# The edge pass of a graph network layer: group steps, an identity product for gathered rows, and VectorE constants in PSUM

## What was changed

The pass is regrouped from steps of pairs to steps of single groups, with four gather buffers of one group each where there were two of a pair (the same size in all). The product of TensorE leaves its banks open (`stop=False`), and two products with an f32 identity, 512 columns wide, add the gathered rows of each group in PSUM; VectorE's addition of them goes, and ScalarE squares and VectorE scales straight from `pre_ps`. The bias row `lnb` and the `iota` row of the one-hot comparison are copied once to PSUM, and VectorE reads them there. The edge counts are made by a weight of one column instead of 128, and enter the message product as a second, one-row product with the bias `l2_b`, so that VectorE adds to `acc` once per group instead of twice. The sums of all groups share one PSUM bank.

```diff
+RING = 4
+HEAD, DRAIN = 4, 2
...
-        win_sum = sb("win_sum", [P, 2, WIN])
-        gath = sb("gath", [P, 2, 2, GT, FEAT])
+        win_sum = sb("win_sum", [P, 2, 2 * WIN])
+        gath = sb("gath", [P, RING, GT, FEAT])
         onehot = sb("onehot", [P, 4, GT, WIN])
         edge_t = sb("edge_t", [P, 2, GROUP])
         win_q = sb("win_q", [P, 2, FEAT])
-        z = sb("z", [P, 2, 2, GT, FEAT])
-        ssum = sb("ssum", [P, 2, 2 * GT])
-        nt = sb("nt", [P, 3, 2 * GT])
+        z = sb("z", [P, 2, GT, FEAT])
+        ssum = sb("ssum", [P, 2, GT])
+        nt = sb("nt", [P, 2, 3, GT])
...
+        sums_ps, counts_ps, msg_ps = agg_ps[:, 0, 0:WIN], agg_ps[0:1, 0, WIN:2 * WIN], agg_ps[:, 0, 2 * WIN:3 * WIN]
+        iota, lnb_ps = agg_ps[:, 1, 0:WIN], agg_ps[:, 1, P:P + FEAT]
...
+        def ring_gathered(g, slot):
+
+            return 16 * HALF * ((g - slot) // RING + 1) if isinstance(g, int) else HALF * 4 * (g - slot) + 16 * HALF
+
+        def over_groups(eng, step):
+
+            for k in range(HEAD):
+                step(k, k % RING, k // 2)
+            with eng.Fori(0, (GROUPS - HEAD) // RING - 1) as i:
+                for j in range(RING):
+                    step(RING * i + (HEAD + j), j, 2 * i + (HEAD + j) // 2)
+            for k in range(GROUPS - RING, GROUPS + DRAIN):
+                step(k, k % RING, k // 2)
...
         def pass_gpsimd(pool):
+            def step(k, slot, p):
+                if not is_group(k):
+                    return
+                if slot % 2 == 0:
+                    pool.wait_ge(src_in[slot // 2], slot_loaded(p, slot // 2))
+
+                if later(k, RING):
+                    pool.wait_ge(gath_added, 2 * k - 6)
+
+                pool.sem_inc(gather_turn, 1)
+                for t in range(GT):
+                    at = slot % 2 * GT + t
+                    pool.indirect_dma_start(
+                        out=gath[:, slot, t, :], out_offset=None, in_=p_table,
+                        in_offset=bass.IndirectOffsetOnAxis(
+                            ap=src_s[:, slot // 2, at:at + 1].bitcast(U32), axis=0),
+                    ).then_inc(gathered[slot][t // HALF], 16)
+            over_groups(pool, step)
...
         def pass_vector(dve):
-            def one_hot(g, slot, reused):
-
-
-                if reused:
+            def one_hot(g, slot):
+
+                if later(g, RING):
                     dve.wait_ge(agg_ready, g - 3)
                 nc.vector.tensor_tensor(
                     onehot[:, slot, :, :],
-                    iota[:, :].unsqueeze(1).to_broadcast([P, GT, WIN]),
+                    iota.unsqueeze(1).to_broadcast([P, GT, WIN]),
                     rel[:, bass.ds(g * GT, GT)].unsqueeze(2).to_broadcast([P, GT, WIN]),
                     ALU.is_equal).then_inc(s_ready, 1)
 
-            def window_start(g):
-                return dve.value_load(base[0:1, bass.ds(g, 1)], min_val=0, max_val=NODES)
-
-            def add_count_term(g, h, start):
-
+            def add_messages(g):
+
+                start = dve.value_load(base[0:1, bass.ds(g, 1)], min_val=0, max_val=NODES)
                 dve.wait_ge(msg_ready, g + 1)
 
-                if not (isinstance(g, int) and g == 0):
-                    dve.wait_ge(agg_added, 2 * g)
+                if later(g, 1):
+                    dve.wait_ge(agg_added, g)
                 window = acc[:, bass.ds(start, WIN)]
-                nc.vector.scalar_tensor_tensor(window, agg_ps[:, h, WIN:2 * WIN], cols[:, 5:6], window,
-                                               ALU.mult, ALU.add).then_inc(agg_added, 1)
-
-            def add_messages(g, h, start):
-
-                dve.wait_ge(agg_added, 2 * g + 1)
-                window = acc[:, bass.ds(start, WIN)]
-                nc.vector.tensor_tensor(window, window, msg_ps(h), ALU.add).then_inc(agg_added, 1)
-
-            def add_sums(g, h):
-                start = window_start(g)
-                add_count_term(g, h, start)
-                add_messages(g, h, start)
-
-            def add_gathered(p, par, h, warm):
-
-                g = 2 * p + h
-                dve.wait_ge(pre_ready, g + 1)
-
-                if warm:
-                    dve.wait_ge(gelu_ready, 2 * g - 6)
-                for a in range(2):
-                    t = slice(a * HALF, (a + 1) * HALF)
-                    dve.wait_ge(gathered[par][h][a], HALF * slot_loaded(p, par))
+                nc.vector.tensor_tensor(window, window, msg_ps, ALU.add).then_inc(agg_added, 1)
...
+            def normalise(g, h):
+
+                dve.wait_ge(nt_step, NT_STEPS * g + NT_STEPS)
+
+                if later(g, 2):
+                    dve.wait_ge(gelu_ready, 2 * g - 2)
+                for t in range(GT):
+                    ins = nc.vector.scalar_tensor_tensor(
+                        z[:, h, t, :], pre_ps[:, h, t * FEAT:(t + 1) * FEAT], nt[:, h, 1, t:t + 1],
+                        lng_b[:, :], ALU.mult, ALU.mult)
+                    if t % HALF == HALF - 1:
+                        ins.then_inc(norm_step, 1)
+                for b in range(2):
+                    dve.wait_ge(norm_step, 2 * g + b + 1)
+                    t = slice(b * HALF, (b + 1) * HALF)
                     nc.vector.tensor_tensor(
-                        z[:, par, h, t, :],
-                        pre_ps[:, h, :].rearrange("p (t f) -> p t f", t=GT)[:, t, :],
-                        gath[:, par, h, t, :], ALU.add).then_inc(sum_ready, 1)
...
-                        lnb_b[:, :].unsqueeze(1).to_broadcast([P, HALF, FEAT]),
+                        z[:, h, t, :], z[:, h, t, :], lnb_ps.unsqueeze(1).to_broadcast([P, HALF, FEAT]),
                         ALU.add).then_inc(z_ready, 1)
...
+            def step(k, j, p):
+                if is_group(k + 2):
+                    one_hot(k + 2, (j + 2) % RING)
+                if later(k, 2):
+                    add_messages(k - 2)
+                if is_group(k):
+                    rstd(k, j % 2)
+                    normalise(k, j % 2)
+
+            one_hot(0, 0)
+            one_hot(1, 1)
+            over_groups(dve, step)
...
-                        act.wait_ge(sum_ready, 2 * g + 1 + t // HALF)
-                    ins = nc.scalar.activation(gel[:, h, t, :], z[:, par, h, t, :], ACT.Square,
-                                               accum_out=ssum[:, par, h * GT + t:h * GT + t + 1])
+                        act.wait_ge(gath_added, 2 * g + 1 + t // HALF)
+                    ins = nc.scalar.activation(z[:, h, t, :], pre_ps[:, h, t * FEAT:(t + 1) * FEAT], ACT.Square,
+                                               accum_out=ssum[:, h, t:t + 1])
...
+            def step(k, j, p):
+                if is_group(k):
+                    squares(k, j % 2)
+                if is_group(k + 2):
+                    copy_one_hot(k + 2, j % 2)
+                if later(k, 1) and is_group(k - 1):
+                    gelu(k - 1, (j - 1) % 2)
+                    copy_sums(k - 1, (j - 1) % 2)
+
+            copy_one_hot(0, 0)
+            copy_one_hot(1, 1)
+            over_groups(act, step)
...
-            def product(g, h, reused):
+            def product(g, h):
 
                 pe.wait_ge(oht_copied, g + 1)
                 pe.wait_ge(rbf_in[h], slot_loaded(g, h))
                 pe.wait_ge(q_in[h], slot_loaded(g, h))
-
-                if reused:
-                    pe.wait_ge(sum_ready, 2 * g - 2)
                 for t in range(GT):
+
+                    if t % HALF == 0 and later(g, 2):
+                        pe.wait_ge(norm_step, 2 * g - 3 + t // HALF)
                     ins = nc.tensor.matmul(pre_ps[:, h, t * FEAT:(t + 1) * FEAT],
                                            edge_t[:, h, t * P:(t + 1) * P], win_q[:, h, :],
-                                           start=True, stop=True)
+                                           start=(t % HALF == 0), stop=False, skip_group_check=True)
                 ins.then_inc(pre_ready, 1)
 
-            def sums(g, h, slot, reused):
-
-
-                if reused:
-                    pe.wait_ge(agg_added, 2 * g - 2)
+            def add_gathered(g, slot, b):
+
+                pe.wait_ge(gathered[slot][b], ring_gathered(g, slot))
+                rows = gath[:, slot, b * HALF:(b + 1) * HALF, :].rearrange("p t f -> p (t f)")
+                nc.tensor.matmul(pre_ps[:, slot % 2, b * BANK:(b + 1) * BANK], ident[:, :], rows,
+                                 start=False, stop=True, skip_group_check=True).then_inc(gath_added, 1)
+
+            def sums(g, h, slot):
+
+                if later(g, 1):
+                    pe.wait_ge(agg_added, g)
                 for t in range(GT):
                     if t % HALF == 0:
                         pe.wait_ge(gelu_ready, 2 * g + 1 + t // HALF)
-                    nc.tensor.matmul(agg_ps[:, h, 0:WIN], gel[:, h, t, :], onehot[:, slot, t, :],
+                    nc.tensor.matmul(sums_ps, gel[:, h, t, :], onehot[:, slot, t, :],
```

(221 more changed lines are left out.)

71 lines of the change are left out of this document (11 added, 60 removed).

## The computation

```python
h = jnp.maximum(_layernorm(x), 0.0)
edge_attr = rbf @ rtm_w.T + rtm_b
xf = layernorm(h @ ntm_w.T + ntm_b, norm_g, norm_b)      # 128 features
i, j = edge_index                                         # src, dst (sorted)
cat = jnp.concatenate((xf[i], xf[j], edge_attr), axis=-1)
e = layernorm(cat @ l1_w.T + l1_b, ln_g, ln_b)
m = gelu(e) @ l2_w.T + l2_b
agg = jax.ops.segment_sum(m, j, num_segments=6250)
out = x + agg @ mtn_w.T
```

## Baseline

| what | value |
|---|---|
| time, median of 3 runs | 1234.54 us (1233.61 to 1234.85) |
| the profiled execution, span | 1234.9 us |
| PE busy | 973.8 us (79%) |
| PEld busy | 898.7 us (73%) |
| DVE busy | 858.7 us (70%) |
| POOL busy | 839.7 us (68%) |
| ACT busy | 581.3 us (47%) |
| chain that ended last | POOL 64%, issue 22%, PE 6%, DVE 4% |

### Its profile

The page is one execution under the profiler, slowest core; times in us unless marked ns, Lnnn a source line. Parts: engine busy times, 40 slices in busy tenths (PEclk is TensorE's granted clock), DMA queues, the critical chain, the costliest instruction groups (busy, mean ns, idle before and its releaser), DMA issues.

```text
span 1234.9 us, 24161 instructions
## 1 busy us (share of the span) xinstructions
PE 973.8 (79%) x5771; PEld 898.7 (73%) x5771; DVE 858.7 (70%) x3110; ACT 581.3 (47%) x2249; POOL 839.7 (68%) x847
## 2 busy tenths in 40 slices
PE   6984787878787878787887788788878787878767
PEld 4763677878676878777777787777778687768656
DVE  6862767676767676776767676868676767676764
ACT  4962454545454545444444444454545454545432
POOL 2006777777777777777777777777777777777720
PEclk9996757676767676666667666666676766676758
DMA  7332222222222222222222222222222222222205
GB/s 226 112 114 70 70 64 72 62 74 61 73 62 73 62 74 60 74 62 68 66 68 66 68 68 68 66 68 67 63 72 63 71 62 74 60 74 62 63 20 208
DMA packets 77096, 93.61 MB, mean 76 GB/s; under 512 B 26034, under 2 KB 60300, under 8 KB 77068
## 3 DMA queue, kind: packets, MB, share of 16 engines
q0 software_dynamic: 26624, 54.58, 16.7%
q1 hardware_dynamic: 49292, 38.58, 10.8%
q10 hardware_dynamic: 1152, 0.13, 0.1%
HBM read 80.34 MB, written 12.88 MB: 75 GB/s over the span
## 4 chain that ended last, share of the span: by engine, by line
POOL 64%; issue 22%; PE 6%; DVE 4%; DMA 1%; ACT 1%; POOLq 1%; DVEq 0%; SPq 0%; ACTq 0%
POOL gath L305 64%; PE pre_ps L673 2%; PE agg_ps L776 1%; PE pre_ps L803 1%; DVE bn L931 1%; DVE z L401 1%; PE agg_ps L809 1%; PE oht_ps L788 1%; POOLq L301 0%; DMA x_s<-in_x 0%; DVE z L410 0%; ACT gel L478 0%; DMA q_table<-pq_s 0%; PE agg_ps L550 0%; DVE pq_s L922 0%
## 5 line engine op out<-in xcount | busy, mean ns | idle before, releaser
L305 POOL DMA_INDIRECT gath<-p_table,src_s x832 | 830.7, 998 | 342.2 <-issue 342.2
L550 PE MATMUL agg_ps<-onehot,gel 128*128 128x80 f32 x1664 | 415.7, 402 | 112.7 <-ACT gel L489 105.8
L550 PEld LDWEIGHTS agg_ps<-onehot,gel 128*128 128x128 f32 x1664 | 384.1, 286 | 138.6 <-ACT gel L489 122.9
L537 PE MATMUL pre_ps<-win_q,edge_t 128*128 128x128 f32 x1664 | 322.5, 373 | 99.4 <-ACT edge_t L458 94.8
L537 PEld LDWEIGHTS pre_ps<-win_q,edge_t 128*128 128x128 f32 x1664 | 299.0, 278 | 119.4 <-issue 112.3
L361 DVE TENSOR_TENSOR z<-pre_ps,gath 128x512 f32<-128x512 f32 x208 | 138.5, 686 | 295.7 <-DMA gath<-p_table,src_s 295.7
L489 ACT ACTIVATE gel<-z 128x512 f32<-128x512 f32 x208 | 131.0, 630 | 384.3 <-DVE z L410 384.1
L478 ACT ACTIVATE gel<-z 128x128 f32<-128x128 f32 x832 | 245.1, 296 | 120.0 <-DVE z L361 119.1
L401 DVE SCALAR_TENSOR_TENSOR z<-z,nt,lng_b 128x128 f32<-128x128 f32 x832 | 262.0, 347 | 1.9
L552 PE MATMUL agg_ps<-onehot,ones_bf 128*128 128x80 bf16 x832 | 209.2, 251 | 0.0
L552 PEld LDWEIGHTS agg_ps<-onehot,ones_bf 128*128 128x128 bf16 x832 | 168.6, 203 | 0.0
(11 more groups left out here) (90 smaller groups left out, 507.0 us busy)
## 6 DMA issues: line engine op xcount, KB each, us to landing
edge_t<-in_rbf_t SPq DMA_DIRECT2D x104, 128.0 KB
gath<-p_table,src_s POOLq DMA_INDIRECT x832, 2.5
x_s<-in_x SPq DMA_DIRECT2D x12, 512.0 KB, 4.4
out<-x_s SPq DMA_DIRECT2D x12, 512.0 KB
win_q<-q_table SPq DMA_DIRECT2D x104, 40.0 KB
p_table<-pq_s SPq DMA_DIRECT2D x12, 256.0 KB, 2.3
q_table<-pq_s SPq DMA_DIRECT2D x12, 256.0 KB, 2.8
src_s<-in_src SPq DMA_DIRECT2D x52, 8.0 KB
```

The costliest lines, as they stand in the source:

```text
L305: pool.indirect_dma_start(out=gath[:, par, h, t, :], out_offset=None, in_=p_table, in_offset=bass.IndirectOffsetOnAxis(ap=src_s[:, par, h ...
L537: ins = nc.tensor.matmul(pre_ps[:, h, t * FEAT:(t + 1) * FEAT], edge_t[:, h, t * P:(t + 1) * P], win_q[:, h, :], start=True, stop=True)
L550: nc.tensor.matmul(agg_ps[:, h, 0:WIN], gel[:, h, t, :], onehot[:, slot, t, :], start=(t == 0), stop=(t == GT - 1), skip_group_check=True)
```

## Measured

Slower: a run takes 6.2% more time than it did.

The changed kernel takes 1309.33 us (median of 4 runs, 1308.73 to 1314.28) against 1234.07 us before, a ratio of 1.0615 with a 95% interval of 1.0595 to 1.0635. It is 6% slower; the forecast was 1190 us.

The account below looks back on a forecast made before the run. The prediction took GpSimd's 832 gathers to bound the edge pass, with TensorE's added work not delaying them. Counting 45 us of 47 us saved on gathers and nothing from VectorE's dropped addition, it took 1234.07 to 1190 us, range 1180 to 1220.

Parts of the forecast that it names:

- TensorE nears the group's 10 us: Edge pass: TensorE, busy 838 of 1060 us at clock 0.66, nears 10 us per group with the added work.
- gathers go on undelayed: Edge pass: GpSimd's gathers were expected never to wait for TensorE, given the full clock when busier and four gather buffers.
- identity products: TensorE, per group: as many f32 columns as the product of one group, which took 3.58 us at the low clock.
- a busier TensorE gets the full clock: TensorE in the edge pass: it had the full clock when busier in the first 90 us; no size given.
- Four gather buffers absorb slow spells: Gather buffers in the edge pass: four would cover TensorE's slow spells, so gathers run on undelayed; no size given.
- The gain: GpSimd's gathers: with bias and comparison constant in PSUM, 832 gathers go from 998 to 942 ns; 47 us, 45 counted.
- The slower end that the prediction named: TensorE in the edge pass: clock stays low, 11.4 us per group instead of 10.4, about 1335 us; chance of slower 0.13.
- One reading: Start of the edge pass before the change: gathers were read as running from about 92 us to 1182 us.

## Review

### Why the prediction was wrong

- **Main cause.** The change made TensorE the limit of the edge pass: 10.9 us per group (1132.0 us from the first gather to the last, over 104 groups), where eight undisturbed gathers need 9.98 us. Two additions to TensorE's work did it together: the products with an identity that add the gathered rows in PSUM, and the counts by a weight of one column, which look like a saving. The prediction priced the first and overlooked the second. With nothing but this weight put back to 128 columns, the kernel took 1194.8 us instead of 1309.3, and 3.3% less than before the change (1235.8 us in the same comparison).
- **How the one-column weight costs time.** At the full clock a tile of the sums (a product with 128 columns of weight, then a count) took 0.29 us before and 0.51 us with the one-column weight: weight loads hardly overlap any more with the product ahead of them. Over eight tiles that is 1.7 us of TensorE per group, for a load that shrank from 0.14 to 0.08 us. Why the overlap is lost was not isolated.
- **The step that failed.** The prediction went from "TensorE nears the group's 10 us" to "gathers go on undelayed". The sum behind that step had no term for the counts: their new weight was put at nothing, without a reason, and cost 1.7 us per group at the full clock, with a lower clock on top (0.80 in the mean, against 0.92 with the weight put back). TensorE was busy 8.3 us per group before the change, 10.6 us in the changed kernel and 8.0 us with the counts at 128 columns again. The sum was also read too low: by the prediction's own rows, 838 us for the 101 groups of the stretch are 8.3 us per group, and with up to 3.6 us of identity products TensorE would need up to 11.9 us, which is past the 10 us and not near them. So the forecast hung on the clock.
- **The clock.** The prediction took it that a busier TensorE gets the full clock, because it had it in the first 90 us. The granted clock did rise, from 0.66 to 0.80, and to 0.92 with the counts at 128 columns, but not with the busy time. From 90 to 1150 us TensorE was busy 838 us at 0.66 before the change, 835 us at 0.92 with the counts at 128 columns, 992 us at 0.78 with the identity products cut short, and 1024 us at 0.80 in the changed kernel. In 10-us windows of the changed kernel the clock goes 0.69, 1.00, 0.50, 0.99 from 600 us on, with TensorE busy for 9.6 to 10 us in each:

```profile
600.00:610.00 10.00, 10.00 (x48) 6.89 (x46) 4.63 (x20) 4.21 (x19) 7.55 (x8) 0.69 0.25 70
610.00:620.00 10.00, 9.64 (x61) 7.11 (x60) 6.88 (x27) 4.52 (x20) 6.45 (x7) 1.00 0.23 64
620.00:630.00 10.00, 10.00 (x35) 7.06 (x36) 4.36 (x16) 4.51 (x20) 7.56 (x9) 0.50 0.19 52
630.00:640.00 10.00, 9.64 (x63) 7.25 (x61) 5.95 (x22) 4.26 (x20) 5.30 (x7) 0.99 0.18 53
```

  In this stretch the clock falls at about 619.9 us, within the sums. In the kernel before it falls within the sums as well, at about 608.7 us, where loads still overlap: there the row of the same product goes from 0.42 to 0.66 us. So the lost overlap alone does not explain the fall, and what does was not isolated.

```profile
608.41 0.42 PE L550 MATMUL agg_ps<-onehot,gel 128*128 128x80 f32 x2
...
608.70 0.66 PE L550 MATMUL agg_ps<-onehot,gel 128*128 128x80 f32 x2
```

- **The identity products were sized nearly rightly.** At most 3.6 us per group was forecast, the price of another product of as many columns at the low clock. They took 3.2 us in the mean (334.8 us over 104 groups) and 4.0 us where the clock was low (from 599.5 us on, two of 2.0 us). Cut to 32 of 512 columns, with the one-column counts kept, the kernel took 1194.3 us. Without the one-column weight, or without most of the identity products, TensorE fits beside the gathers; with both in full it does not.
- **The buffers.** "Four gather buffers absorb slow spells" did not help: the gathers waited 0.3 us for a buffer and 100.5 us for lists of source indices, which SP issues behind loads that wait for TensorE. More buffers would let gathers run further ahead, but the pass ends only when TensorE is through with every group, and its excess of 0.9 us in each of 104 groups is 94 us in all (argued, not run).
- **The gain was right, and was hidden.** Gathers fell from 998 to 944 ns, as forecast, 45 us in all; with the counts at 128 columns this shows as 1194.8 us, close to the 1190 us predicted. With the two constants (the bias row and the comparison's row) put back into SBUF on top of that, the kernel took 1328.1 us: in steps of single groups the gain of the constants in PSUM is 133 us, because there VectorE's two additions of the bias and its comparison, which then read SBUF alone, follow one another.
- **The slower end that the prediction named had the right direction, and its number came near in part by luck.** It named 1335 us, with TensorE the limit at 11.4 us per group, and gave a slower end a chance of 0.13; measured were 1309 us and 10.9 us. But it had this from the identity products at a clock that stays low. With these products and the counts at 128 columns the clock rose to 0.92 and the kernel got faster; it took the one-column weight as well to make it slower.
- **One reading was wrong, without consequence:** the first gather of the kernel before begins at 98.75 us, not at about 92.

### What to carry to other kernels

Where the diff changes the shape of a weight, read from the trace whether its loads overlap with the products before them; a smaller weight between full ones can cost more than it saves (here 0.51 against 0.29 us per pair). When an engine with idle time is given work, add up all that it gets per step, at the clock that the trace grants, and compare it with the pace of the engine that leads: here TensorE went from 8.3 to 10.6 us busy per group, past the 9.98 us that eight gathers take, by two additions; with the one put back, or most of the other taken away, the gathers led again. And where VectorE runs beside GpSimd's gathers, look at how its additions and comparisons with both operands in SBUF stand to one another: spread out they cost 0.4 us per group here, back to back 1.3 us (135 us over 104 groups).

### What the runs showed of the hardware that was not expected

- With a product with a weight of one column between products of 128 columns, weight loads hardly overlap with the products any more: 0.51 us per tile instead of 0.29 at the full clock. A weight of one row shows no such loss at the full clock (0.44 us, against 0.39 us with 128 rows).
- The granted clock of TensorE was 0.50 in a window of 10 us in which its records leave no idle time. Over the same 1060 us it was 0.66 in one kernel and 0.92 in another with the same busy time (838 and 835 us).
- A gather that meets three VectorE instructions in a row (two additions and a comparison) with both operands in SBUF took 2.51 us instead of 0.94: it does not get in between them. An addition of the same size that reads one operand from PSUM leaves it at 0.94 us, and four scalings with both tensors in SBUF left it at 0.95 us.
